# Normalising attention weights instead of weighted rows in a four-layer graph network

## What was changed

The unnormalised exponentials used to be split as they are, and the division by their sum scaled the rows (`wvH` by ScalarE, `wvL` by VectorE, four tiles each). Now the reciprocal is taken tile by tile (`rs0` to `rs3`), ScalarE scales `E` in place with one more pass over each of the four tiles before it copies `pH`, and the unscaled rows are split as soon as the first layer norm has given them: ScalarE copies the high part in two halves, GpSimd subtracts the low part (`xl`), VectorE has no part in it. All plans but that of the DMA queue are in a new order, and the banks are assigned anew (that table and the declarations of the semaphores are left out below).

```diff
         3.LX 0.out 4.LA
     """,
     "gpsimd": """
-        2.mask3 1.n3.0 1.n3.1 2.pL0 2.pL1 2.pL2 2.pL3 3.whole0 3.xb 3.whole1 3.whole2 3.mask0 3.mask1 2.n2.0
-        2.n2.1 2.af0 3.whole3 2.af1 3.mask2 3.n1.0 2.af2 3.n1.1 2.af3 1.n4.0 1.n4.1 4.xs0 4.xs1
+        2.af0 3.n1.0 2.af1 2.af2 3.n1.1 3.mask3 2.af3 4.xs0 4.xs1 1.n4.0 1.n4.1 3.xl0 2.n3.0 2.n3.1 3.pL0 4.xb
+        3.xl1 3.pL1 3.pL2 3.pL3 4.whole0 4.whole1 4.mask0 4.mask1 4.whole2 4.whole3 3.n2.0 4.mask2 3.n2.1
     """,
     "scalar": """
-        2.ex0 1.S1.0 1.S1.1 3.r1.1 3.h1.1 2.er1 2.ex1 1.Xc1 1.S2.0 1.S2.1 1.S3.0 3.s2.0 3.s2.1 1.S3.1 1.PV0
-        1.S4.0 1.S4.1 1.S5.0 2.zT0 1.S5.1 3.deg 2.zT1 1.S6.0 1.S6.1 1.S7.0 1.S7.1 2.G0 2.G1 1.PV1 2.A0 4.xs0
-        4.aT0 4.aT1 4.xs1 4.aT2 4.aT3 2.A1 3.z0 3.z1 3.z2 3.e0 3.z3 3.p0 3.e1 4.g0.0 3.e2 3.p1 3.p2 4.g0.1 3.e3
-        2.vT0 2.vT1 3.wv0 3.p3 3.wv1 4.r0.0 2.Xp0 4.h0.0 2.Xh0 4.r0.1 2.Xp1 2.Xh1 4.h0.1 3.y0 2.Xc0 2.Xn0 2.Xn1
-        4.s1.0 4.s1.1 2.S0.0 3.y1 2.S0.1 4.r1.0 3.er0 4.h1.0
+        2.ex0 1.S1.0 1.S1.1 1.S2.0 1.Xc1 1.S2.1 3.r1.1 3.h1.1 2.er1 2.ex1 1.S3.0 1.S3.1 3.s2.0 1.S4.0 3.s2.1
+        1.PV0 1.S4.1 1.S5.0 1.S5.1 2.zT0 1.S6.0 2.zT1 3.wv0 1.S6.1 2.G0 1.S7.0 1.S7.1 2.G1 3.wv1 1.PV1 2.A0
+        4.xs0 4.xs1 4.aT0 4.aT1 4.aT2 4.aT3 3.z0 3.z1 3.z2 3.z3 2.A1 3.e0 3.e1 3.e2 3.p0 4.g0.0 4.g0.1 3.p1 3.p2
+        2.vT0 2.vT1 3.e3 4.r0.0 4.r0.1 4.h0.0 4.h0.1 3.p3 2.Xp0 2.Xh0 2.Xp1 2.Xh1 4.s1.0 4.s1.1 2.Xc0 2.Xn0
+        2.Xn1 3.y0 4.deg 2.S0.0 3.y1 2.S0.1 4.r1.0 4.h1.0 3.er0
     """,
     "vector": """
-        1.Xc0 2.rdeg 3.s1.0 1.S0.0 1.S0.1 3.s1.1 2.y1 1.S1.0 1.S1.1 3.h1.0 2.er0 2.at0 1.S2.0 1.S2.1 2.n2.0
-        3.h1.1 2.er1 1.Xc1 1.S3.0 2.at1 1.S3.1 2.n2.1 3.s2.0 3.s2.1 1.S4.0 1.S4.1 3.a2.0 1.S5.0 1.S5.1 1.T0
-        2.zT0 1.S6.0 1.S6.1 3.n1.0 2.zT1 3.a2.1 1.S7.0 1.S7.1 3.n1.1 3.d0 2.G0 2.G1 1.T1 1.n4.0 3.d1 1.n4.1 2.u0
-        2.ag0 2.n3.0 4.aT0 4.aT1 4.aT2 4.aT3 2.u1 3.m0 3.m1 2.ag1 3.m2 2.n3.1 4.g0.0 3.m3 4.g0.1 3.rs 2.vT0
-        2.vT1 3.wv0 3.wv1 2.Xl0 4.h0.0 4.h0.1 2.Xl1 3.y0
+        1.Xl0 1.Xl1 3.s1.0 3.s1.1 1.Xc0 2.y0 1.S0.0 1.S0.1 2.y1 1.S1.0 1.S1.1 3.h1.0 2.er0 1.S2.0 2.at0 1.S2.1
+        2.n2.0 1.Xc1 1.S3.0 1.S3.1 3.h1.1 2.er1 1.S4.0 1.S4.1 2.at1 3.s2.0 3.s2.1 2.n2.1 1.S5.0 1.S5.1 3.a2.0
+        3.n1.0 1.S6.0 1.S6.1 2.zT0 2.zT1 3.a2.1 3.n1.1 1.S7.0 1.S7.1 2.G0 3.d0 1.T0 2.G1 3.d1 1.T1 1.n4.0 1.n4.1
+        2.u0 2.ag0 2.n3.0 4.aT0 4.aT1 4.aT2 4.aT3 3.m0 3.m1 3.m2 3.m3 2.u1 3.rs0 2.ag1 3.rs1 2.n3.1 3.rs2 4.g0.0
+        4.g0.1 2.vT0 2.vT1 3.rs3 4.h0.0 4.h0.1 3.rdeg
     """,
     "tensor": """
-        3.at0 2.Xc0 2.Xn0 2.Xn1 4.s1.0 4.s1.1 2.S0 3.at1 2.S1 4.a1.0 3.hp0 2.PV0 2.S2 4.a1.1 3.hp1 2.Xc1 2.PV1
-        2.S3 4.s2.0 4.s2.1 2.PV2 2.S4 2.PV3 4.a2.0 2.S5 3.zT0 2.T0 3.zT1 2.PV4 2.S6 4.a2.1 2.PV5 2.S7 3.G0 3.G1
-        2.PV6 2.PV7 3.A0 2.T1 5.aT0 5.aT1 3.ag0 3.ag1 5.aT2 5.aT3 3.A1 4.bc 5.a0.0 5.a0.1 3.vT0 3.vT1 5.w0.0
-        5.w0.1 3.Xp0 3.Xp1
+        2.hp1 1.PV2 1.S4 3.s2.0 3.s2.1 1.PV3 1.S5 3.a2.0 1.PV4 1.S6 2.zT0 2.zT1 3.a2.1 1.PV5 1.S7 2.G0 2.G1 1.T0
+        1.PV6 1.PV7 2.A0 1.T1 4.aT0 2.ag0 2.ag1 4.aT1 4.aT2 4.aT3 3.bc 2.A1 4.a0.0 4.a0.1 4.w0.0 2.vT0 2.vT1
+        4.w0.1 2.Xp0 2.Xp1 4.s1.0 4.s1.1 2.Xc0 2.Xn0 2.Xn1 3.at0 2.S0 3.at1 2.S1 4.a1.0 3.hp0 2.PV0 2.S2 4.a1.1
+        2.Xc1 2.PV1 2.S3
     """,
 }
...
                     pool.wait_ge(act_p.sem, act_p.at(b, t))
                     pool.tensor_tensor(pL[:, t, :], E[:, t, :], f32(pH[:, t, :]), ALU.subtract)\
                         .then_inc(pool_pL.sem, 1)
+                elif name[:2] == "xl":
+                    q = int(name[2])
+                    rows = slice(2 * q, 2 * q + 2)
+                    pool.wait_ge(act_wv.sem, act_wv.at(b, q))
+                    pool.tensor_tensor(wvL[:, rows, :], x1[:, rows, :], f32(wvH[:, rows, :]), ALU.subtract)\
+                        .then_inc(pool_wv.sem, 1)
                 elif name[:2] == "af":
                     m = int(name[2])
                     pool.wait_ge(dve_aT.sem, dve_aT.at(b, m))
...
                                    accum_out=ssum[:, t:t + 1]).then_inc(act_e.sem, 1)
                 elif name[0] == "p":
                     t = int(name[1])
-                    act.wait_ge(act_e.sem, act_e.at(b, t))
+                    act.wait_ge(dve_rs.sem, dve_rs.at(b, t))
+                    act.activation(E[:, t, :], E[:, t, :], ACT.Copy, scale=rsum[:, t:t + 1]).then_inc(act_en.sem, 1)
+                    act.wait_ge(act_en.sem, act_en.at(b, t))
                     act.activation(pH[:, t, :], E[:, t, :], ACT.Copy).then_inc(act_p.sem, 1)
                 elif name[:2] == "wv":
                     q = int(name[2])
-                    act.wait_ge(dve_rs.sem, dve_rs.at(b, 0))
+                    rows = slice(2 * q, 2 * q + 2)
+                    act.wait_ge(pool_ln["1"].sem, pool_ln["1"].at(b, q))
                     if b >= 1:
                         act.wait_ge(pe_at.sem, pe_at.at(b - 1, 1))
-                    for j in range(2):
-                        t = 2 * q + j
-                        last = act.activation(wvH[:, t, :], x1[:, t, :], ACT.Copy,
-                                              scale=rsum[:, t:t + 1])
-                    last.then_inc(act_wv.sem, 1)
+                    act.activation(wvH[:, rows, :], x1[:, rows, :], ACT.Copy).then_inc(act_wv.sem, 1)
                 elif name[0] == "G":
                     q = int(name[1])
                     act.wait_ge(pe_G.sem, pe_G.at(b, q))
...
                     dve.wait_ge(pool_mask.sem, pool_mask.at(b, t))
                     dve.tensor_tensor_reduce(out=e, in0=e, in1=mask[:, t, :], scale=-1.0, scalar=3.0e38, op0=ALU.add,
                                              op1=ALU.min, accum_out=nmax[:, t:t + 1]).then_inc(dve_m.sem, 1)
-                elif name == "rs":
-                    dve.wait_ge(act_e.sem, act_e.at(b, 3))
-                    dve.reciprocal(rsum[:], ssum[:]).then_inc(dve_rs.sem, 1)
-                elif name[:2] == "wv":
-                    q = int(name[2])
-                    dve.wait_ge(act_wv.sem, act_wv.at(b, q))
-                    for j in range(2):
-                        t = 2 * q + j
-                        last = dve.scalar_tensor_tensor(out=wvL[:, t, :], in0=x1[:, t, :],
-                                                        scalar=rsum[:, t:t + 1], in1=f32(wvH[:, t, :]),
-                                                        op0=ALU.mult, op1=ALU.subtract)
-                    last.then_inc(dve_wv.sem, 1)
+                elif name[:2] == "rs":
+                    t = int(name[2])
+                    dve.wait_ge(act_e.sem, act_e.at(b, t))
+                    dve.reciprocal(rsum[:, t:t + 1], ssum[:, t:t + 1]).then_inc(dve_rs.sem, 1)
                 elif name[:2] == "er":
                     q = int(name[2])
                     dve.wait_ge(act_ex.sem, act_ex.at(b, q))
...
                     last.then_inc(pe_bc.sem, 1)
                 elif name[:2] == "at":
                     h = int(name[2])
-                    pe.wait_ge(dve_wv.sem, dve_wv.at(b, 1))
+                    pe.wait_ge(pool_wv.sem, pool_wv.at(b, 1))
                     pe.wait_ge(pool_pL.sem, pool_pL.at(b, 3))
                     free(name, b)
                     product(bank(name), [((tile(wvH, t, h), tile(wvL, t, h)), (pH[:, t, :], pL[:, t, :])) for t in tt])\
...
```

More of the change, by code:

```diff
@@ L53 @@
 BANK = {
[L54 to L63, removed]
@@ L64 @@
-    "hp0": (0, (("dve_s1", 1, -1), ("dve_y", 0, 0),)),
+    "hp1": (6, (("dve_h1", 0, -1), ("dve_y", 0, 0),)),
+    "S4": (2, (("dve_S", 7, 0),)),
+    "s2.0": (1, (("dve_h1", 1, 0),)),
+    "s2.1": (0, (("dve_Xc", 1, 2), ("dve_at", 0, 1), ("dve_h0", 0, 0),)),
+    "S5": (2, (("dve_S", 9, 0),)),
+    "a2.0": (6, (("dve_at", 1, 1), ("dve_h1", 0, 0),)),
+    "PV1": (7, (("act_PV", 0, 0),)),
+    "S6": (0, (("dve_s2", 1, -2), ("dve_Xc", 1, 0),), (("dve_s2", 0, -2), ("dve_S", 3, 0),), (("dve_S", 11, 0),)),
@@ new lines @@
+    "zT0": (5, (("dve_S", 11, 1), ("dve_y", 1, 0),)),
+    "zT1": (6, (("dve_a2", 0, -1), ("dve_at", 1, 0),)),
+    "a2.1": (4, (("dve_S", 11, 2), ("dve_aT", 0, 0),)),
+    "S7": (1, (("dve_S", 13, 0),), (("dve_a2", 1, -2), ("dve_S", 11, 0),)),
+    "G0": (0, (("dve_S", 13, 1), ("dve_s2", 1, -1),)),
+    "G1": (6, (("dve_zT", 1, 0),)),
+    "T0": (5, (("dve_zT", 0, -1), ("dve_S", 11, 0),)),
[9 rows of a table added]
+    "A1": (4, (("dve_aT", 0, -2), ("dve_S", 15, 1),)),
+    "a0.0": (0, (("dve_aT", 1, 0),)),
+    "a0.1": (3, (("act_z", 3, 1),)),
@@ new lines @@
+    "w0.0": (0, (("dve_g0", 0, 0),)),
+    "vT0": (6, (("dve_ag", 1, 0),)),
+    "vT1": (5, (("dve_aT", 3, -2), ("dve_T", 0, 1),)),
+    "w0.1": (1, (("dve_aT", 2, 0),)),
+    "Xp0": (3, (("dve_g0", 1, -2), ("act_z", 3, -1), ("dve_S", 15, 1),)),
+    "Xp1": (2, (("dve_T", 1, 1),)),
+    "s1.0": (5, (("dve_vT", 1, 2), ("dve_aT", 3, 0),)),
+    "s1.1": (1, (("dve_h0", 1, 0),)),
+    "Xc0": (3, (("dve_Xl", 0, 0),)),
+    "Xn0": (4, (("act_A", 1, 0),)),
```

(21 more changed lines are left out.)

## The program it belongs to

```python
x = _layernorm(x + gcn(x, adj, W1, b1, W2, b2, W3, b3))      # three graph convolutions
Wh = x @ W                                                   # attention layer
e = leaky_relu(Wh @ a[:256] + swapaxes(Wh @ a[256:], 1, 2), 0.2)
attention = softmax(where(adj > 0.5, e, -9e15), axis=1)      # over the nodes s of a column t
x = _layernorm(x + elu(einsum('bst,bto->bso', attention, Wh)))
x = _layernorm(x + relu(concat(x, adj @ x / deg) @ W_sage.T))
x = _layernorm(x + relu(tanh(adj * (Xc @ Xp.T)) @ Xp))       # eight heads
```

## The kernel as it stood

| | before |
|---|---|
| median of 3 runs (range) | 1292.86 us (1292.32 to 1294.38) |
| the profiled execution: time, span | 1292.68 us, 1290.9 us |
| busy: TensorE, VectorE | 1178.8 us (91%), 973.0 us (75%) |
| busy: ScalarE, GpSimd | 830.2 us (64%), 747.1 us (58%) |
| chain that ended last | PE 70%, POOL 18%, DVE 5%, issue 4%, ACT 1% |
| split of xT by VectorE (L596), 128x512 | 685 ns, mean of 96 |
| subtraction of pL by GpSimd (L377), 128x512 | 1349 ns, mean of 64 |
| masking by GpSimd (L372), 128x512 | 1941 ns, mean of 64 |

### Profiler output for the unedited kernel

The page is one execution under the profiler, slowest core; times in us unless marked ns, Lnnn a source line. Parts: engine busy times, 40 slices in busy tenths (PEclk is TensorE's granted clock), DMA queues, the critical chain, the costliest instruction groups (busy, mean ns, idle before and its releaser), DMA issues.

```text
span 1290.9 us, 23221 instructions
## 1 busy us (share of the span) xinstructions
PE 1178.8 (91%) x8502; PEld 912.4 (71%) x8502; DVE 973.0 (75%) x1924; ACT 830.2 (64%) x1409; POOL 747.1 (58%) x952
## 2 busy tenths in 40 slices
PE   6688999999999999999999999999999999996854
PEld 5578778777777777777776867777786777774531
DVE  3457787887878788787878778787878878785845
ACT  2264767676676767677577767767676766765634
POOL 5147565684756567575656658475556747564321
PEclk8889999999999999999999999999999999997978
DMA  4101010020201001020101101020100202000000
GB/s 111 49 1 50 1 37 31 1 66 1 67 1 50 18 25 42 1 67 1 50 18 34 34 1 66 1 67 1 43 25 1 66 1 67 1 1 17 2 17 17
DMA packets 30768, 37.05 MB, mean 29 GB/s; under 512 B 4672, under 2 KB 22208, under 8 KB 30656
## 3 DMA queue, kind: packets, MB, share of 16 engines
q1 hardware_dynamic: 30656, 35.56, 8.7%
HBM read 27.17 MB, written 8.39 MB: 28 GB/s over the span
## 4 chain that ended last, share of the span: by engine, by line
PE 70%; POOL 18%; DVE 5%; issue 4%; ACT 1%; DMA 1%; POOLq 0%; SPq 0%; DVEq 0%; ACTq 0%
PE PS L791 47%; PE PS L947 9%; PE PS L934 9%; POOL x L345 6%; POOL rstd L340 4%; PE PS L808 3%; POOL sL L355 3%; POOL mask L372 2%; DVE attn L735 2%; POOL veps L337 1%; POOL nmean L338 1%; PE PS L955 1%; DVE stats L600 1%; PE PS L921 1%; DVE x L741 1%
## 5 line engine op out<-in xcount | busy, mean ns | idle before, releaser
L735 DVE TENSOR_TENSOR attn<-PS,adjF 128x1024 f32<-128x1024 f32 x256 | 302.1, 1217 | 34.6 <-PE PS L934 34.3
L536 ACT ACTIVATE attn<-attn 128x1024 f32<-128x1024 f32 x256 | 263.6, 1054 | 95.2 <-DVE attn L735 93.7
L367 POOL TENSOR_TENSOR mask<-adjH,adjL 128x512 f32<-128x512 f32 x64 | 82.7, 1305 | 188.3 <-PE PS L791 188.2
L337 POOL TENSOR_SCALAR veps<-mv 128x2 f32<-128x2 f32 x128 | 32.3, 252 | 230.2 <-DVE mv L604 222.0
L345 POOL TENSOR_SCALAR x<-x,nmean,rstd 128x256 f32<-128x256 f32 x256 | 142.4, 564 | 23.8 <-POOL rstd L340 23.8
L947 PE MATMUL PS<-attn,A 128*32 128x512 f32 x1024 | 134.1, 607 | 4.3 <-ACT attn L536 3.9
L596 DVE TENSOR_TENSOR xTL<-PS,xTH 128x512 fp32r<-128x512 f32 x96 | 65.7, 685 | 89.9 <-ACT xTH L452 62.5
L372 POOL TENSOR_SCALAR mask<-mask 128x512 f32<-128x512 f32 x64 | 124.2, 1941 | 5.6
L791 PE MATMUL PS<-adjH,sH 128*128 128x512 f32 x256 | 105.7, 413 | 15.6 <-DVE adjL L596 14.1
L384 POOL TENSOR_TENSOR adjF<-adjH,adjL 128x512 f32<-128x512 f32 x64 | 83.0, 1297 | 52.9 <-DVE attn L735 52.8
L791 PE MATMUL PS<-adjH,sL 128*128 128x512 f32 x256 | 101.2, 395 | 0.0
(11 more groups left out here) (147 smaller groups left out, 3722.5 us busy)
## 6 DMA issues: line engine op xcount, KB each, us to landing
adjN<-in_adj SPq DMA_DIRECT2D x16, 1024.0 KB, 5.5
x<-in_x SPq DMA_DIRECT2D x16, 512.0 KB, 3.9
out<-x SPq DMA_DIRECT2D x16, 512.0 KB, 2.9
raw<-in_L_gnn_W SPq DMA_DIRECT2D x4, 256.0 KB, 6.8
raw<-in_L_gnn_W SPq DMA_DIRECT2D x1, 512.0 KB, 4.8
raw<-in_L_gnn_Wp SPq DMA_DIRECT2D x2, 128.0 KB, 5.2
bias<-in_L_gnn_b SPq DMA_DIRECT2D x1, 128.0 KB, 4.5
raw<-in_L_gnn_C SPq DMA_DIRECT2D x8, 4.0 KB, 1.6
```

Source lines behind the costliest of these rows:

```text
L367: pool.tensor_tensor(mask[:, m, :], f32(adjH[p][:, m, :]), f32(adjL[p][:, m, :]), ALU.add)\
L536: act.activation(a[:], a[:], ACT.Tanh).then_inc(act_S.sem, 1)
L735: dve.tensor_tensor(attn[(2 * i + j) % 4][:], PS[:, first:first + 2, :], adjF[:, m:m + 1, :].broadcast_to([P, 2, N]), ALU.mult).then_inc(d ...
```

## A guess before measuring

TensorE was taken to bound the kernel; new waits of about 2 us and up to 0.5 us against 2.05 us saved gave 0.3 us more per graph, some 4 us over 16: 1297 us, between 1276 and 1316.

## Measured

The edit hardly moved the run time (+0.49%).

The changed kernel takes 1300.16 us (median of 5 runs, 1299.21 to 1300.59) against 1292.86 us before: 7.3 us slower, a ratio of 1.0049 with a 95% interval from 1.0035 to 1.0063. The profiled execution has a span of 1297.4 us against 1290.9 us.

What follows compares the result with a forecast made beforehand.

Steps and rivals of the forecast that it cites:

- TensorE's time between products decides, the other engines have room: TensorE, busy 96.74 us of 100, bounds the kernel; VectorE is busy 79, ScalarE 72, GpSimd 59; only TensorE's idle time can move.
- The moved arithmetic is off the path: ScalarE gains some 1.7 us per graph, GpSimd two subtractions, VectorE loses its weighted rows; none is near full.
- Both old gaps close: TensorE's waits near the attention layer, 0.86 us before the first a0 product and 1.19 us before vT, should go.
- w0.0 waits about 2 us, because ScalarE comes late to g0 after z, e and the doubled p0: TensorE behind a0.1: about 2 us of waiting for g0; ScalarE has about 7 us of work ahead of it.
- Up to 0.5 us before s1.0: TensorE: a new wait of up to 0.5 us before s1.0, counted per graph.
- If w0.0 waits 1.3 us only, the kernel takes 1281 us: Strongest opposite case: g0 early, nothing else opens, 0.75 us less per graph, about 1281 us; chance of faster 0.37.
- 0.3 us more per graph: Sum on TensorE: about 2 us and up to 0.5 us of new waits against 2.05 us saved; some 4 us over 16.

## Afterwards

### Why the prediction was nearly right, and where its sum was off

It forecast 1297 us and measured was 1300.16 us. The two profiled executions are 6.5 us apart, and 5.1 us of that lie in TensorE's steady turn, which takes 74.56 instead of 74.17 us, over 13 turns. The main cause: in the new order the product w0.0 stands directly behind a0.1 and waits for a0.1's own result to pass through ScalarE's copy and VectorE's split, and the steps behind it start late in turn. From a0.1 to s1.0 that costs 0.89 us a turn, while the gap before a0.0, which the new order closes, gives back only 0.74 us; with 0.06 us from products that have new neighbours, every turn is 0.21 us longer. The rest has another cause: five of the 13 turns are 0.48 us longer still, 2.4 us in all, because the product Xc0 waits for VectorE behind `rdeg`, a small operation that took 2.5 us there beside GpSimd's subtractions and 0.16 us before. This is read from the turns of one trace against each other; no run moved `rdeg`. Another 1.6 us lie in the draining, whose cause was not tried.

- *TensorE's time between products decides, the other engines have room.* Right. With ScalarE's added pass left out of the changed kernel the time stayed at 1300.41 us.
- *The moved arithmetic is off the path.* Right in the new order for ScalarE's added pass, though ScalarE gained 2.3 us per graph and not the 1.7 us of the forecast. Not quite right for the rest: the two reciprocals ahead of the third norm and GpSimd's new subtraction help to make that norm late, as shown below. In the old order, with the few steps put in that it needs, the new arithmetic took 1326.67 us, 2.5 us more per turn, of which 1.0 us came from where the split of the rows had been put and 1.4 us lay before products whose operands come through ScalarE behind the doubled passes and through VectorE. The new order is thus not an independent choice: with at0 behind s1, Xc0 and Xn its trace shows no wait for the later weights.
- *Both old gaps close.* Nearly: that before a0.0 went from 1.05 to 0.24 us between starts. The one before vT is gone, but only its owner changed: a0.1's last product was followed 1.58 us later by vT before and is followed 1.80 us later by w0.0 now, at a pitch of 0.23 us.
- *w0.0 waits about 2 us, because ScalarE comes late to g0 after z, e and the doubled p0.* The wait is there, 1.42 us, the reason was wrong. ScalarE is not late: without the added pass it idled 0.75 us before the second g0 copy, and the wait stayed at 1.4 us. It is the bare way, the 0.6 and 0.7 us that the prediction itself gave as the least; the term should have been 1.4.
- *Up to 0.5 us before s1.0.* It starts 0.12 us late.
- *If w0.0 waits 1.3 us only, the kernel takes 1281 us.* The wait was nearly that short, and the kernel slower all the same: the condition that nothing else opens failed. vT behind w0.0 has only w0.1 to cover the split of its result, so Xp0 starts 0.36 us late; Xp0 itself takes 0.13 us more behind that wait, and in five turns Xc0 is late.
- *0.3 us more per graph.* Measured 0.39 over the steady turns. The terms differ, and the sum agrees by luck: the waits before w0.0 and s1.0 were 0.6 and 0.4 us shorter than forecast, and the late start of Xp0 and the late Xc0, which the forecast did not have, made up for most of it.

That the place of w0.0 has this price is shown by four runs. Moved ahead of vT in the kernel before, it cost 17.9 us (1310.65 against 1292.80 us, run beside it). Moved back in the changed kernel, it cost too, 1316.86 us, since there the third norm comes later: its rows were done 1.5 us after the start of the last a0.1 product before (578.83 to 580.36 us), and are done 2.6 us after it now (in nine of ten turns read; in the one shown 2.9 us, 579.94 to 582.86). And with vT taken from the rows ahead of that norm, the two places took 1281.31 us (vT first) and 1294.08 us (w0.0 first). So two ways end 1.4 us or more behind a0.1, the one through g0 and the one through the norm, and each order can hide only one behind the other's work. Why the norm is late shows on GpSimd, timelines of before and after (the second half of the third norm, from its first small operation to its rows):

```profile
577.85 0.23 POOL L337 TENSOR_SCALAR veps<-mv 128x2 f32<-128x2 f32 x1
...
579.26 1.10 POOL L345 TENSOR_SCALAR x<-x,nmean,rstd 128x256 f32<-128x256 f32 x2 [0.18 <-POOL rstd L340]
```

```profile
580.35 0.23 POOL L338 TENSOR_SCALAR veps<-mv 128x2 f32<-128x2 f32 x1 [0.40 <-DVE mv L610]
...
581.75 1.11 POOL L346 TENSOR_SCALAR x<-x,nmean,rstd 128x256 f32<-128x256 f32 x2 [0.18 <-POOL rstd L341]
```

Before, GpSimd went straight on from its own work; now it waits for VectorE. From the end of the last adjacency split VectorE takes 5.4 us instead of 4.2 us (mean of ten turns) to the end of its part of the norm. Some 0.6 us of the 1.2 us more are the fourth m, which stood behind the norm before (three stood ahead of it then too). The other half is moved arithmetic: two of the new reciprocals, 0.12 us each, and the first m, which takes 1.03 instead of 0.68 us while GpSimd's new subtraction of the rows' low part runs beside it. A usual turn, GpSimd's line and the first two m:

```profile
648.01 1.29 POOL L384 TENSOR_TENSOR wvL<-x,wvH 128x512 fp32r<-128x512 f32 x1
648.81 1.04 DVE L659 CUSTOM_DVE_ANT_0 E<-E,mask 128x512 f32<-128x512 f32 x1
649.78 0.68 DVE L659 CUSTOM_DVE_ANT_0 E<-E,mask 128x512 f32<-128x512 f32 x1
```

That an earlier u1 would win the time back was not tried, nor another place of `rdeg`.

The profile's own sums pointed the wrong way here: the waits that it lists before TensorE's products fell by 4.2 us in the steady part, and TensorE's busy time rose by 9.0 us. With the same products, at the same pitch inside the steps (0.23 us at 512 columns in both), that is time between starts which is counted as busy. The Trainium skill says in "Perfetto Trace Analysis", sections "Identifying the Most-Contended Engine" and "Tensor Engine Instruction (MATMUL, LD_WEIGHTS)", that a matmul's end is computed, and that matmul busy time is a poor measure of how close a kernel is to the roofline, because products are pipelined. This trace agrees so far that products shown 0.39 us long start every 0.23 us.

### What to carry to other kernels

A product that needs the result of the product right ahead of it, through a copy and a split, costs that whole way on a full engine: put independent work of at least that length between, and check that this work's own operand is ready, or the wait only changes its name. On TensorE compare starts of steps between two traces, not busy and idle sums: gaps shorter than a product's overlap are counted as busy. When arithmetic moves to an engine with room, ask which copies stand behind it in that engine's plan: in this case leaving the added pass out won nothing in the new order, while the same arithmetic in the old order cost 2.5 us a turn. And compare the turns of one trace with each other: a small operation that is stretched in some of them shows only there.

### What the runs showed of the hardware

- Of products of 512 columns, the first behind a wait or behind a transpose starts its successor 0.31 to 0.34 us later instead of 0.23 us, and the next three or four run at 0.23 to 0.24 us: after 581.75 us the next starts come at 582.08, 582.31 and 582.55 us. A gap thus costs about 0.1 us more than its wait.
- Where full products of 256 columns meet the heads' products, which use 32 rows or columns of the array, the last pitch is 0.21 instead of 0.12 us, in both kernels. hp1, moved between S3 and PV2, pays this at both ends (1.43 to 1.63 us). The last pitch of G1 is 0.21 us where a head's product follows and 0.13 us where a transpose does. The Trainium skill, "TensorEngine Tiling (Array Packing)", section "Key Properties", says that a change of the tiling mode drains TensorE, and gives no price; these rows agree, with about 0.09 us for each change.
- A ScalarE pass that scales by a column of numbers took 0.73 us where the plain copy of the same 128x512 tile took 0.63 us.
- VectorE's `rdeg`, 128x4 numbers, took 0.16 us in the kernel before. In the changed one it runs beside GpSimd's subtractions of pL (1.3 us each): it took 0.33, 1.25 to 1.30 or 2.53 to 2.55 us in the eight turns of graphs 4 to 11, and ended each time within 0.05 us of the end of one of them. The first m took 1.03 instead of 0.68 us beside the subtraction of the rows' low part; beside GpSimd's masking, in the kernel before, it took its 0.68 us.
